# Small operand tiles of a graph-attention and mixture-of-experts kernel padded to 128 rows, and a weight spreading placed later

**Trace summary.** The page is one execution under the profiler, slowest core; times in us unless marked ns, Lnnn a source line. Parts: engine busy times, 40 slices in busy tenths (PEclk is TensorE's granted clock), DMA queues, the critical chain, the costliest instruction groups (busy, mean ns, idle before and its releaser), DMA issues.

```text
span 152.7 us, 3127 instructions; the slowest of 8 cores (147.3 to 152.7 us)
## 1 busy us (share of the span) xinstructions
PE 143.3 (94%) x1019; PEld 134.6 (88%) x1019; DVE 102.4 (67%) x455; ACT 84.3 (55%) x171; POOL 43.2 (28%) x77
## 2 busy tenths in 40 slices
PE   5999785997999999999999999999999999999991
PEld 5879675986999999999879998998988999999991
DVE  0225597499999899985797966385793527536543
ACT  3243866757389638788394787427064362256220
POOL 6302153396726321532823033002222002200000
PEclk9999997899999999999999999999999999999999
DMA  3779910000000100000001000000200000020001
GB/s 110 229 185 289 290 39 2 2 0 0 2 4 0 36 4 0 0 0 0 4 2 52 0 6 0 0 0 0 71 4 0 0 4 0 0 69 0 4 0 52
DMA packets 8919, 5.58 MB, mean 37 GB/s; under 512 B 948, under 2 KB 8392, under 8 KB 8904
## 3 DMA queue, kind: packets, MB, share of 16 engines
q1 hardware_dynamic: 8752, 5.33, 12.6%
q10 hardware_dynamic: 152, 0.07, 0.2%
HBM read 4.34 MB, written 1.05 MB: 35 GB/s over the span
## 4 chain that ended last, share of the span: by engine, by line
PE 66%; DVE 4%; issue 1%; DVEq 0%
PE y_bank L820 33%; PE hid_bank L852 9%; PE hid_bank L853 8%; PE hid_bank L858 8%; PE bank_c L938 2%; DVE acc L592 2%; PE bank_b L950 2%; PE bank_a L962 1%; PE bank_b L862 1%; PE bank_a L862 1%; DVE x_norm L598 1%; DVE mask L663 1%; PE bank_a L976 1%; DVE score L669 0%; PE bank_a L969 0%
## 5 line engine op out<-in xcount | busy, mean ns | idle before, releaser
L468 ACT ACTIVATE hid<-hid_bank,b_sb 128x384 f32<-128x384 f32 (+2 forms) x80 | 44.9, 601 | 35.0 <-PE hid_bank L858 28.0
L820 PE MATMUL y_bank<-W_sb,hid 128*128 128x128 f32 x504 | 60.9, 275 | 0.9 <-DVE acc L592 0.9
L820 PEld LDWEIGHTS y_bank<-W_sb,hid 128*128 128x128 f32 x504 | 59.4, 192 | 1.8 <-issue 1.2
L592 DVE SCALAR_TENSOR_TENSOR acc<-y_bank,gate,acc 128x128 f32<-128x128 f32 x126 | 36.2, 344 | 21.8 <-PE y_bank L820 21.2
L852 PE MATMUL hid_bank<-xn_hi,W_lo 128*128 128x384 f32 (+2 forms) x80 | 30.3, 380 | 0.1
L853 PE MATMUL hid_bank<-xn_hi,W_hi 128*128 128x384 f32 (+2 forms) x80 | 27.9, 349 | 0.0
L858 PE MATMUL hid_bank<-xn_lo,W_hi 128*128 128x384 f32 (+2 forms) x80 | 27.1, 349 | 0.0
L869 PE MATMUL hid_bank<-ident 128*128 128x128 f32 x96 | 17.4, 343 | 1.6 <-POOL ident L341 1.6
L869 PEld LDWEIGHTS hid_bank<-ident 128*128 128x128 f32 x96 | 15.4, 185 | 1.6 <-POOL ident L341 1.6
L852 PEld LDWEIGHTS hid_bank<-xn_hi,W_lo 128*128 128x128 f32 x80 | 15.1, 189 | 1.5 <-ACT hid L468 0.3
L858 PEld LDWEIGHTS hid_bank<-xn_lo,W_hi 128*128 128x128 f32 x80 | 14.9, 188 | 1.5
(11 more groups left out here) (132 smaller groups left out, 170.6 us busy)
## 6 DMA issues: line engine op xcount, KB each, us to landing
W_sb<-L_ffn_W_dram SPq DMA_DIRECT2D x4, 256.0 KB, 6.5
x_in<-x_dram SPq DMA_DIRECT2D x2, 256.0 KB, 6.0
adj_in<-adj_dram SPq DMA_DIRECT2D x2, 256.0 KB, 5.8
out_dram<-acc SPq DMA_DIRECT2D x2, 256.0 KB, 3.4
x_in<-x_dram SPq DMA_DIRECT2D x2, 192.0 KB, 4.7
adj_in<-adj_dram SPq DMA_DIRECT2D x2, 192.0 KB, 4.6
out_dram<-acc SPq DMA_DIRECT2D x2, 192.0 KB, 2.1
x_in<-x_dram SPq DMA_DIRECT2D x1, 128.0 KB, 2.8
```

Source lines behind the costliest of these rows:

```text
L468: a.activation(hid[e % NH][:, h, 0:tokens], hid_bank[m % NHB][:, 0:tokens], ACT.Gelu, bias=b1_sb[:, m:m + 1]).then_inc(act[m], 1)
L592: ins = v.scalar_tensor_tensor(acc[q][:, j, :], y[:, j * D:(j + 1) * D], gate[q][:, j, e:e + 1], acc[q][:, j, :], ALU.mult, ALU.add)
L820: ins = t.matmul(y[:, j * D:(j + 1) * D], hid[e % NH][:, h, cols], W2_sb[:, e * HH + h, :], start=(h == 0), stop=(h == HH - 1))
```

**Starting point.**

| | before |
|---|---|
| time, median of 3 | 154.12 us (153.87 to 154.83) |
| span of the profiled execution, slowest core | 152.7 us (its own device time is not recorded) |
| spans of the 8 cores | 147.3 to 152.7 us |
| TensorE busy, slowest core | 143.3 us, 94% |
| VectorE / ScalarE / GpSimd busy | 102.4 / 84.3 / 43.2 us |
| chain that ended last | TensorE 66% of the span, VectorE 4% |

**Computes.**

```python
h = layernorm(x)                                   # per node, 128 features
Wh = h @ W                                         # 128 x 128
s1, s2 = Wh @ a[:128], Wh @ a[128:]                # two scores for each node
e = leaky_relu(s1[:, :, None] + s2[:, None, :], 0.2)
att = softmax(where(adj > 0, e, -9e15), axis=2)
x = x + gelu(layernorm(att @ Wh) * gamma + beta)   # GAT gamma and beta

xn = layernorm(x) * ffn_gamma + ffn_beta
logits = xn @ Wr + br                              # 8 experts
w = softmax(top2(logits))
y = sum over e of w[e] * (gelu(xn @ W1[e] + b1[e]) @ W2[e] + b2[e])    # hidden size 256
out = x + y
```

**Modification.**

`a`, the GAT gamma and beta, and `b1` go into tiles of 128 rows that VectorE clears first; each load waits until its tile is clear. The two rows of `a` go to rows 126 and 127, so that its full transpose leaves them in the two columns beside W's. `W_a` multiplies by 128 columns instead of 2, of which 2 are used, and gamma and beta are spread by a square of ones over 128 rows. In TensorE's list `gnn_rows` stands behind `scores.0` and `node_scores.1`; the runs of `warm` around it change from 3 before it and 20 behind to 2 and 13, and 11 in place of 3 stand ahead of `ffn_norm.0`; there are 96 in all as before. In ScalarE's list `gnn_rows` stands behind `node_scores.1`. The lists are cut here to their starts.

```diff
 "PE": """
-        warm.0 warm.0 warm.0 warm.0 warm.0 warm.0 warm.0 warm.0 warm.0 warm.0 node_scores.0 turn_W.0 warm.0
-        warm.0 warm.0 W_a.0 warm.0 warm.0 mix.0 warm.0 warm.0 warm.0 gnn_rows.0 scores.0 node_scores.1 warm.0
-        warm.0 warm.0 warm.0 warm.0 warm.0 warm.0 warm.0 warm.0 warm.0 warm.0 warm.0 warm.0 warm.0 warm.0
-        warm.0 warm.0 warm.0 warm.0 warm.0 probT.0 warm.0 warm.0 warm.0 warm.0 warm.0 warm.0 project.0 mix.1
-        scores.1 warm.0 warm.0 warm.0 warm.0 warm.0 warm.0 warm.0 warm.0 warm.0 warm.0 warm.0 warm.0 warm.0
-        warm.0 warm.0 warm.0 warm.0 warm.0 warm.0 warm.0 warm.0 warm.0 warm.0 warm.0 turn_rows.0 warm.0 warm.0
-        warm.0 ffn_norm.0 warm.0 warm.0 warm.0 warm.0 warm.0 probT.1 warm.0 warm.0 warm.0 warm.0 warm.0 warm.0
-        logits.0 warm.0 warm.0 warm.0 warm.0 warm.0 warm.0 warm.0 warm.0 warm.0 warm.0 warm.0 warm.0 warm.0
-        warm.0 project.1 up.0.0 up.0.1 down.0.0 up.0.2 gatesT.0 down.0.1 bias_term.0 up.0.3 up.0.4 down.0.2
...
+        warm.0 warm.0 warm.0 warm.0 warm.0 warm.0 warm.0 warm.0 warm.0 warm.0 node_scores.0 turn_W.0
+        warm.0 warm.0 warm.0 W_a.0 warm.0 warm.0 mix.0 warm.0 warm.0 scores.0 node_scores.1 gnn_rows.0
+        warm.0 warm.0 warm.0 warm.0 warm.0 warm.0 warm.0 warm.0 warm.0 warm.0 warm.0 warm.0 warm.0
+        probT.0 warm.0 warm.0 warm.0 warm.0 warm.0 warm.0 project.0 mix.1 scores.1 warm.0 warm.0 warm.0
+        warm.0 warm.0 warm.0 warm.0 warm.0 warm.0 warm.0 warm.0 warm.0 warm.0 warm.0 warm.0 warm.0
+        warm.0 warm.0 warm.0 warm.0 warm.0 warm.0 warm.0 warm.0 turn_rows.0 warm.0 warm.0 warm.0 warm.0
+        warm.0 warm.0 warm.0 warm.0 warm.0 warm.0 warm.0 ffn_norm.0 warm.0 warm.0 warm.0 warm.0 warm.0
+        probT.1 warm.0 warm.0 warm.0 warm.0 warm.0 warm.0 logits.0 warm.0 warm.0 warm.0 warm.0 warm.0
+        warm.0 warm.0 warm.0 warm.0 warm.0 warm.0 warm.0 warm.0 warm.0 project.1 up.0.0 up.0.1 down.0.0
...
 "ACT": """
-        node_scores.0 turn_W.0 W_a.0 scores.0 mix.0 gnn_rows.0 softmax.0 split_W1_hi.0 probT.0 node_scores.1
+        node_scores.0 turn_W.0 W_a.0 scores.0 mix.0 softmax.0 split_W1_hi.0 probT.0 node_scores.1 gnn_rows.0
...
-        a_rows = sb("a_rows", [2, D])
+
+        a_rows = sb("a_rows", [128, D])
         centre = sb("centre", [128, 128])
         Wa = sb("Wa", [128, 2, D])
-        ones_row = sb("ones_row", [1, 128])
-        gnn_rows = sb("gnn_rows", [1, 2, D])
+
+        ones_square = sb("ones_square", [128, 128])
+        gnn_rows = sb("gnn_rows", [128, 2, D])
         gnn_gain_bias = sb("gnn_gain_bias", [128, 2, D])
...
         W2_sb = sb("W2_sb", [128, E * HH, D])
-        b1_rows = sb("b1_rows", [E * HH, 128])
+        b1_rows = sb("b1_rows", [128, 128])
         b1_sb = sb("b1_sb", [128, E * HH])
...
         ones_ready, eps_records = sem("ones_ready"), sem("eps_records")
+        rows_clear = sem("rows_clear")
+        A_ROWS_CLEAR, GNN_ROWS_CLEAR, B1_ROWS_CLEAR = 1, 2, 3
         centre_filled, centre_ready = sem("centre_filled"), sem("centre_ready")
...
                 sp.dma_start(W1_sb[:, rows_of, :], W1v[:, rows_of, :]).then_inc(W1_loaded[part], 16)
-            sp.dma_start(b1_rows[:, :], b1.rearrange("e (a p) -> (e a) p", p=128)).then_inc(b1_loaded, 16)
+            sp.wait_ge(rows_clear, B1_ROWS_CLEAR)
+            sp.dma_start(b1_rows[0:uses, :], b1.rearrange("e (a p) -> (e a) p", p=128)).then_inc(b1_loaded, 16)
             sp.dma_start(b2_rows[:, :], b2.partition_broadcast(128 // E)).then_inc(b2_loaded, 16)
...
             g.memset(e_base[:, :], E_BASE).then_inc(consts_ready, 1)
-            g.memset(ones_row[:, :], 1.0).then_inc(ones_ready, 1)
+            g.memset(ones_square[:, :], 1.0).then_inc(ones_ready, 1)
             for e in range(E):
...
             scalar.dma_start(W_sb[:, :], gnn_W).then_inc(w_loaded, 16)
-            scalar.dma_start(a_rows[:, :], gnn_a.rearrange("(r k) o -> (o r) k", r=2)).then_inc(w_loaded, 16)
-            scalar.dma_start(gnn_rows[:, 0, :], gnn_gamma.unsqueeze(0)).then_inc(gnn_loaded, 16)
-            scalar.dma_start(gnn_rows[:, 1, :], gnn_beta.unsqueeze(0)).then_inc(gnn_loaded, 16)
+            scalar.wait_ge(rows_clear, A_ROWS_CLEAR)
+            scalar.dma_start(a_rows[126:128, :], gnn_a.rearrange("(r k) o -> (o r) k", r=2)).then_inc(w_loaded, 16)
+            scalar.wait_ge(rows_clear, GNN_ROWS_CLEAR)
+            scalar.dma_start(gnn_rows[0:1, 0, :], gnn_gamma.unsqueeze(0)).then_inc(gnn_loaded, 16)
+            scalar.dma_start(gnn_rows[0:1, 1, :], gnn_beta.unsqueeze(0)).then_inc(gnn_loaded, 16)
             def graphs(ap, b):
...
                     scalar.wait_ge(W_turned, 1)
-                    a.copy(W_parts[:, 0:2 + 2 * D], hid_bank[0][:, 0:2 + 2 * D]).then_inc(W_turned_sb, 1)
+                    a.copy(W_parts[:, 0:2 + 2 * D], hid_bank[0][:, D - 2:3 * D]).then_inc(W_turned_sb, 1)
                 if stage == "W_a":
                     scalar.wait_ge(W_a_done, 1)
-                    a.copy(Wa_cols, hid_bank[0][:, 2 + 2 * D:4 + 2 * D]).then_inc(Wa_ready, 1)
+                    a.copy(Wa_cols, hid_bank[0][:, 3 * D:3 * D + 2]).then_inc(Wa_ready, 1)
                 if stage == "gnn_rows":
...
             v = nc.vector
+
+            v.memset(a_rows[:, :], 0.0).then_inc(rows_clear, 1)
+            v.memset(gnn_rows[:, :, :], 0.0).then_inc(rows_clear, 1)
+            v.memset(b1_rows[:, :], 0.0).then_inc(rows_clear, 1)
             def row_stats(src, st, mv, stats_done, aggr_done, value, eps_ready=None):
...
                     pe.wait_ge(centre_ready, 1)
-                    t.transpose(hid_bank[0][:, 0:2], a_rows[:, :], ident[0:2, 0:2])
-                    t.matmul(hid_bank[0][:, 2:2 + D], W_sb[:, :], centre[:, :], start=True, stop=True)
-                    t.matmul(hid_bank[0][:, 2 + D:2 + 2 * D], centre[:, :], W_sb[:, :], start=True, stop=True).then_inc(W_turned, 1)
+                    t.transpose(hid_bank[0][:, 0:D], a_rows[:, :], ident[:, :])
+                    t.matmul(hid_bank[0][:, D:2 * D], W_sb[:, :], centre[:, :], start=True, stop=True)
+                    t.matmul(hid_bank[0][:, 2 * D:3 * D], centre[:, :], W_sb[:, :], start=True, stop=True).then_inc(W_turned, 1)
                 if stage == "W_a":
                     pe.wait_ge(W_turned_sb, 1)
-                    t.matmul(hid_bank[0][:, 2 + 2 * D:4 + 2 * D], WT_centred, a_cols, start=True, stop=True).then_inc(W_a_done, 1)
+                    t.matmul(hid_bank[0][:, 3 * D:4 * D], WT_centred, W_parts[:, 0:D], start=True, stop=True).then_inc(W_a_done, 1)
                 if stage == "gnn_rows":
                     pe.wait_ge(ones_ready, 1)
-                    t.matmul(hid_bank[1][:, 0:2 * D], ones_row[:, :], gnn_rows[:, :, :].rearrange("p r d -> p (r d)"),
+                    t.matmul(hid_bank[1][:, 0:2 * D], ones_square[:, :], gnn_rows[:, :, :].rearrange("p r d -> p (r d)"),
                              start=True, stop=True).then_inc(gnn_spread, 1)
...
                     transposes(hid_bank[1], [Wa_cols[:, r:r + 1].to_broadcast([128, 128]) for r in range(2)])
-                    t.transpose(hid_bank[1][:, 2 * D:2 * D + uses], b1_rows[:, :], ident[0:uses, 0:uses]).then_inc(Wa_done, 1)
+                    t.transpose(hid_bank[1][:, 2 * D:3 * D], b1_rows[:, :], ident[:, :]).then_inc(Wa_done, 1)
                 if stage not in STAGES:
```

More of the change, by code:

```diff
@@ L52 @@
-        warm.0 warm.0 warm.0 warm.0 warm.0 warm.0 warm.0 warm.0 warm.0 warm.0 warm.0 turn_rows.0 warm.0 warm.0
-        warm.0 ffn_norm.0 warm.0 warm.0 warm.0 warm.0 warm.0 probT.1 warm.0 warm.0 warm.0 warm.0 warm.0 warm.0
-        logits.0 warm.0 warm.0 warm.0 warm.0 warm.0 warm.0 warm.0 warm.0 warm.0 warm.0 warm.0 warm.0 warm.0
-        warm.0 project.1 up.0.0 up.0.1 down.0.0 up.0.2 gatesT.0 down.0.1 bias_term.0 up.0.3 up.0.4 down.0.2
-        down.0.3 up.0.5 up.0.6 up.0.7 scores.2 ffn_norm.1 down.0.4 down.0.5 logits.1 up.1.0 down.0.6 down.0.7
@@ L57 @@
[L57 to L61, removed]
@@ L62 @@
-        up.3.6 down.3.2 ffn_norm.4 down.3.3 down.3.4 up.3.7 down.3.5 down.3.6 up.4.0 logits.4 up.4.1 down.3.7
-        down.4.0 up.4.2 down.4.1 gatesT.4 up.4.3 up.4.4 bias_term.4 up.4.5 up.4.6 down.4.2 down.4.3 down.4.4
-        up.4.7 down.4.5 down.4.6 down.4.7
+        warm.0 warm.0 warm.0 warm.0 warm.0 warm.0 warm.0 warm.0 warm.0 warm.0 node_scores.0 turn_W.0
+        warm.0 warm.0 warm.0 W_a.0 warm.0 warm.0 mix.0 warm.0 warm.0 scores.0 node_scores.1 gnn_rows.0
+        warm.0 warm.0 warm.0 warm.0 warm.0 warm.0 warm.0 warm.0 warm.0 warm.0 warm.0 warm.0 warm.0
@@ new lines @@
+        warm.0 warm.0 warm.0 warm.0 warm.0 warm.0 warm.0 warm.0 warm.0 project.1 up.0.0 up.0.1 down.0.0
+        up.0.2 gatesT.0 down.0.1 bias_term.0 up.0.3 up.0.4 down.0.2 down.0.3 up.0.5 up.0.6 up.0.7
+        scores.2 ffn_norm.1 down.0.4 down.0.5 logits.1 up.1.0 down.0.6 down.0.7 probT.2 up.1.1 mix.2
+        up.1.2 project.2 down.1.0 gatesT.1 down.1.1 bias_term.1 up.1.3 up.1.4 up.1.5 scores.3 down.1.2
```

(9 more changed lines are left out.)

**Outcome.** New time over old: 0.9706, so faster.

| | before | after |
|---|---|---|
| time, median of 4 | 154.38 us (153.87 to 154.83) | 149.75 us (149.60 to 150.12) |
| span of the profiled execution, slowest core | 152.7 us | 147.9 us (its time: 149.60 us) |
| spans of the 8 cores | 147.3 to 152.7 us | 146.4 to 147.9 us |
| TensorE busy, slowest core | 143.3 us | 137.6 us |

The ratio is 0.9706, with a 95% interval of 0.9673 to 0.9740: 2.9% faster.

A forecast was written before the change was run, and what follows sets the result against it. The slowest core sets the time through its start-up at half rate, with the shared tail bound by TensorE; 154.1 - 5.4 for a slowest core like core 1, - 0.5 for the move, + 2 for other cores' losses: 150.2 us, range 147.6 to 153.6.

The forecast's parts named there:

- the slow cores now leave the half rate early: TensorE between 4 and 11 us: denser work lets late cores reach full rate like core 1, each gaining up to 5.5 us.
- the whole 5.5 us: First expert product, 30.60 us on core 5 against 25.14 on core 1: lateness ascribed entirely to staying at half rate.
- eight more warming words: Idle 2.31 us ahead of ffn_norm: added warming transposes shorten the gap before the clock drop; no size given.
- The spreading's new place: Gamma and beta spread behind the scores, seven warming words fewer before probT: about 1.2 us less at half rate.
- The wider W a: W a multiplied over 128 columns in the start-up: gives back some 0.2 us.
- the sum: Whole kernel: 154.1 - 5.4 - 0.5 + 2, giving 150.2 us.
- 5.4 us off for a slowest core like the best one: Start-up of the slowest core: it becomes like core 1, taking 5.4 us from 154.1.
- 0.5 for the move: Spreading of gamma and beta moved behind the scores: 0.5 us net saved at full rate.
- 2 for what other cores lose: Other cores: a delay or a clock drop of their own adds 2 us to the time.

**Why the prediction was right, and where a term was wrong.**

**Main cause, as predicted: the slow cores now leave the half rate early.** Before, three of the eight cores in the profile ran TensorE at half rate until 13 to 14 us: twenty warming transposes took 3.2 to 4.0 us there and 2.35 on the others. With all small tiles padded to 128 rows and nothing else changed, they took 2.35 us on all eight cores, and the kernel 150.97 us against 154.49 for the kernel before beside it. Padding only a and W a gave 151.28 us: every core rose before 8 us. Padding only gamma and beta gave 151.11: half of the cores missed the early rise, but got the next one at about 10 to 11 us. The order of the work alone, with the small tiles kept, gave 152.05 us, and one core of its profile still was at half rate until 14 us.

By the Trainium skill, page "TensorE: Matmul & The Clock Gate", section "What's actually happening", the array has two clock levels, "the default state is throttled, and activity releases the throttle". The trace agrees in the levels: 0.24 us for a warming transpose at first, 0.12 later. What the engine did before the rise is told by the runs alone: by the record its multiplications left no idle time on the late cores either, and what differed was the rows or columns of some tiles. With them differed the short waits of the weight loads beside these tiles (0.33 and 0.65 us, shown further down); which of the two the clock answers to, the small tile or the wait, the runs do not separate.

**The second cause was left without a price.** The prediction put the whole 5.5 us between the slowest and the best core on the late rise. Only 3.8 us were. The other 1.66 us were a drop of the granted clock to 0.50 between the y_norm transposes and the first expert product, behind an idle time of 2.31 us; padding the tiles alone did not take it away, and five of eight cores still dropped. The prediction did say that eight more warming words shorten that gap, but gave them no price. They cut it from 2.5 us (2.31 in the kernel before) to 1.65, and no core of the changed kernel drops. With them taken out, some cores drop again and the kernel takes 150.5 to 151.3 us in place of 149.75; with them added to the kernel with padded tiles, 150.97 becomes 149.50 us. So 1.3 to 1.5 us of the gain are theirs. The drop is a matter of chance as well: of the 40 cores in profiles with a gap of 2.3 to 2.5 us 17 dropped there, of the 24 with 1.4 to 1.7 us none.

**The spreading's new place was overestimated.** The prediction took 0.5 us off for spreading gamma and beta behind the scores, with seven warming words fewer behind it. With the padding and the eight words, but this step left out, the kernel took 149.50 us, no more than the 149.75 us with it. The traces show why. After the scores of block 0 are scaled, ScalarE adds them to the mask in two operations that take 0.69 us together, and VectorE can't start before that. In the padded kernel with the old order, VectorE's start comes 1.04 us after the start of the scaling (core 4), in the changed kernel 1.05 us (core 3), and there the releaser is ScalarE's mask. Old order first, then the changed kernel:

```profile
7.16 0.16 DVE L652 TENSOR_TENSOR s<-bank_c,rstd_a 128x4 f32<-128x4 f32 x1 [2.67 <-PE bank_c L938]
...
8.20 0.29 DVE L667 CUSTOM_DVE_ANT_0 mask<-bank_a,mask 128x128 f32<-128x128 f32 x1 [0.31 <-PE bank_a L873]
```

```profile
8.31 0.16 DVE L653 TENSOR_TENSOR s<-bank_c,rstd_a 128x4 f32<-128x4 f32 x1 [3.37 <-PE bank_c L939]
...
8.51 0.69 ACT L517 ACTIVATE mask<-mask,s 128x128 f32<-128x128 f32 x2 [1.29 <-DVE s L653]
...
9.36 0.29 DVE L668 CUSTOM_DVE_ANT_0 mask<-bank_a,mask 128x128 f32<-128x128 f32 x1 [0.61 <-ACT mask L517]
```

The 1.2 us that the prediction put on it at half rate did exist on a late core of the kernel before, where the same distance was 2.41 us (8.38 and 10.79 on core 5); but no core is late any more. At full rate the prediction counted a wait for TensorE where ScalarE's ended at nearly the same time. What is left is a small gain from the seven words. The transposes of prob start 3.77 us after the first values (mix.0) in the changed kernel, and 4.01 us where twenty words stand ahead of them; the first expert product follows at 17.78 and 17.96 us. Core 4 of the changed kernel, then core 4 of the kernel without this step:

```profile
7.07 0.68 PE L939 MATMUL bank_c<-W_parts,xT 128*128 128x130 f32 x4
...
10.84 0.44 PE L874 MATMUL bank_b<-ident,prob 128*128 128x128 f32 x2 [0.22 <-ACT prob L527]
...
24.85 0.36 PE L864 MATMUL hid_bank<-xn_hi,W_lo 128*128 128x256 f32 x1
```

```profile
6.76 0.69 PE L940 MATMUL bank_c<-W_parts,xT 128*128 128x130 f32 x4
...
10.77 0.38 PE L875 MATMUL bank_b<-ident,prob 128*128 128x128 f32 x2
...
24.72 0.36 PE L865 MATMUL hid_bank<-xn_hi,W_lo 128*128 128x256 f32 x1
```

These 0.18 us are small beside the 1.5 us by which the spans of the changed kernel's cores differ, so the time does not show them.

**The wider W a cost nothing.** The prediction had its 128 columns give back some 0.2 us. The multiplication did grow, from 0.59 to 0.80 us at half rate. But the first values (mix.0) started 3.37 us after the turning of x began before (3.76 and 7.13 us, core 5) and 3.36 after (4.01 and 7.37, core 3, at half rate that far): the full tile of a had saved as much just before it.

**Luck in the sum.** The sum took 5.4 us off for a slowest core like the best one, 0.5 for the move, and added 2 for what other cores lose. In spans the best core fell by 0.9 us (147.3 to 146.4) where the sum had 0.5. But 0.8 us of that came with the padding alone (146.5), which the sum had at nothing for a core that was in time already, and not from the move. The slowest core spans 1.5 us more than the best where the sum had 2, and that without a clock drop; with the eight words taken out it was 2.5 us (148.8 and 146.3). So the 0.5 us came out near their size for another reason than the one given, and the 2 us by delays alone, of which 0.81 us are this core's wait for x.

**What to carry to other kernels.**

When the slowest of several cores sets the time, compare the cores first: the same instructions at two different mean durations in one stretch show a rate that some cores have and others miss, and that is worth more than any reordering. Warming work can be undone by small work between it, even where the record shows no idle time of TensorE; in this kernel it paid to make such work 128 x 128, which cost nothing on the path. Fill a gap with warming work until no core shows a drop behind it, and price a reordering on the cores as they will be, not on those that the same change repairs.

**What the runs showed of the hardware that was not expected.**

**The half rate of the start isn't in the granted clock.** Between 0 and 4 us the record of every core, before and after, reads 1.00, while a warming transpose takes 0.24 us, as long as where the record reads 0.50 (with the eight words taken out, six took 1.49 us behind the drop, 0.25 each). On core 5 before it reads 1.00 all through the half rate up to 14 us. The durations tell the rate there, the record doesn't.

**A tile of few rows makes TensorE's weight loads wait.** These are the weight loads (PEld) and multiplications around a and the spreading, on core 5 before:

```profile
4.32 0.18 PEld L879 LDWEIGHTS hid_bank<-ident,a_rows 2*128 2x128 f32 x1 [0.33 <-issue]
...
8.91 0.50 PEld L890 LDWEIGHTS hid_bank<-gnn_rows,ones_row 1*128 1x128 f32 x2 [0.33 <-issue]
...
10.06 0.29 PEld L862 LDWEIGHTS bank_a<-ident,s 128*128 128x128 f32 x2 [0.65 <-issue]
```

and the same with padded tiles and the old lists, on core 4:

```profile
3.77 0.64 PE L873 MATMUL bank_b<-ident,x_in 128*128 128x128 f32 x2
3.98 0.23 PEld L890 LDWEIGHTS hid_bank<-ident,a_rows 128*128 128x128 f32 x1
...
7.18 0.30 PEld L901 LDWEIGHTS hid_bank<-gnn_rows,ones_square 128*128 128x128 f32 x2
```

With two rows the load starts at 4.32 us, when the transposes of x are all but over (3.76 to 4.40 us); with 128 it starts at 3.98, under them, and no load waits around the spreading. The idle 0.33 and 0.65 us around the one-row spreading are those of a core at half rate; on core 1 before, at full rate, they were 0.17 and 0.33. This fits with the full tiles being free, and with cores that had been in time gaining as well: the best span fell from 147.3 to 146.5 us with the padding alone. The spreading's loads take no longer with 128 rows: on cores at full rate the two took 0.29 us from one row and 0.30 from 128. The load of a shows 0.18 us from two rows and 0.23 from 128, where it runs under a transpose. The Trainium skill, "TensorE: Matmul & The Clock Gate", section "LDWEIGHTS (loading the stationary operand)", has the time of a load follow its columns and not its rows; the trace agrees for the spreading (0.29 and 0.30 us), while a's two loads differ by 0.05 us.

**What stays open.** Which of the two early tiles, a's two rows or W a's two columns, held the late cores back was not tried: they were only padded together. The profiles point at W a. With W a of two columns, the 15 cores in time all had the full rate by then (0.38 us), with a's two rows already behind them, and the 9 that had not (0.59 us) all missed the early rise; with W a of 128 columns, 16 of 40 cores ran it at half rate (0.78 to 0.80 us) and all rose within the next 2 us. That does not rule out that a late core is held back by both together. Nor was a spreading from a number of rows between 1 and 128.
